# Expert outputs of a mixture-of-experts block written to a row per token and rank instead of added into accumulators

## What was changed

The routing stage now puts 32 words of place beside each row, one for each expert as with the weights: the row number `6 * token + rank`, where the rank comes from a running sum over the mask of chosen experts. A row of `xs` grows from 292 to 320 words. In the expert stage VectorE copies the word of the slot's expert into a column of integers, and GpSimd scatters the weighted rows to `ys` at those places, without an addition. Rows that are padding have places of their own behind the 24,576 real ones. The accumulators and their clearing go. The second attention reads six rows for a token where it read four accumulators: the first 512 tokens by six loads on SyncE's queue and six additions on VectorE, the others by accumulating DMAs on GpSimd's queue. The last stage reads the six rows of a token in one piece of 6 KB, folds them on VectorE and adds them to x.

```diff
@@ constants @@
-XROWS = E * CAP + P
-XW = D + E + 4
-NSUM = 4
-SROWS = B * L + P
+XROWS = E * CAP + 4 * P
+XW = D + 2 * E
+NSPARE = 4
+YROWS = B * L * TOPK + (E + NSPARE) * P
@@ attention, gpsimd @@
-            def clear(n):
-                for total in cleared:
-                    nc.gpsimd.dma_start(total[bass.ds(n * L, L), :].rearrange("(t p) d -> p t d", p=P),
-                                        zrows[:].unsqueeze(1).broadcast_to([P, TB, D])).then_inc(clear_out, 16)
-            def collect(q, i):
-                wait_alone(pool, owed_in, 16 * (NSUM * q + i))
+            def collect(q, k):
+                wait_alone(pool, owed_in, 16 * (TOPK * (q - 1) + k))
                 nc.gpsimd.dma_start(x_res[:, bass.ds(q * TB, TB), :],
-                                    owed[i][bass.ds(q * L, L), :].rearrange("(t p) d -> p t d", p=P),
+                                    chosen_rows[:, bass.ds(q * TB, TB), k, :],
                                     accum_op=ALU.add).then_inc(owed_in, 16)
...
                 for g in range(G):
-                    if more and owed and g < NSUM:
-                        collect(n + 2, g)
+                    if more and owed is not None and g < 3:
+                        collect(n + 2, 2 * g)
+                        collect(n + 2, 2 * g + 1)
...
-                clear(n)
@@ attention, sync and vector, start of the second attention @@
+            if owed is not None:
+                for k, part in enumerate(first_parts):
+                    sp.dma_start(part, chosen_rows[:, 0:TB, k, :]).then_inc(first_in, 16)
...
+                dve.wait_ge(first_in, 16 * TOPK)
+                for k, part in enumerate(first_parts):
+                    wait(dve, first_added, k)
+                    nc.vector.tensor_tensor(x_res[:, 0:TB, :], part, x_res[:, 0:TB, :], ALU.add).then_inc(first_added, 1)
@@ route, vector, place @@
+                at(nc.vector.tensor_tensor_scan(rank[:].rearrange("p t e -> p (t e)"),
+                                                keep[:].rearrange("p t e -> p (t e)"),
+                                                mask[:].rearrange("p t e -> p (t e)"), 0.0, ALU.mult, ALU.add))
...
-                nc.vector.tensor_copy(xn[p][:, :, D + E:D + E + 1].bitcast(U32),
-                                      tok[:, bass.ds(n * TB, TB)].unsqueeze(2))
+                nc.vector.tensor_tensor(xn[p][:, :, D + E:XW], rank[:],
+                                        tok[:, bass.ds(n * TB, TB)].unsqueeze(2).broadcast_to([P, TB, E]), ALU.add)
@@ experts, gpsimd @@
-            def add_rows(s_, q, j):
+            def send(s_, q, j):
+                wait_alone(pool, place_ready, s_ + 1)
                 wait_alone(pool, y_ready, s_ + 1)
-                wait_alone(pool, y_out[(q - NSUM) % NB], summed(q - NSUM, j))
-                token = xt[q % NX][:, D + E:D + E + 1].bitcast(U32)
-                nc.gpsimd.indirect_dma_start(totals[q % NSUM], bass.IndirectOffsetOnAxis(ap=token, axis=0),
-                                             y[q % NB][:], None, compute_op=ALU.add).then_inc(y_out[q % NB], 16)
+                at = place[:, q % NX:q % NX + 1]
+                nc.gpsimd.indirect_dma_start(ys_dram, bass.IndirectOffsetOnAxis(ap=at, axis=0),
+                                             y[q % NB][:], None).then_inc(y_out[q % NB], 16)
@@ experts, vector @@
+                nc.vector.tensor_copy(place[:, q % NX:q % NX + 1],
+                                      xt[q % NX][:, bass.ds(column + E, 1)]).then_inc(place_ready, 1)
...
+                columns = [None] * (U + QUAD)
                 for q in range(U):
                     s_ = U * j + q
+                    words(mybir.EngineType.DVE, 2, j, q, True, columns)
                     if not (first and q < 1):
                         turned(s_ - 1, q - 1)
-                    inner(s_, q)
+                    inner(s_, q, columns[q + QUAD])
@@ finish @@
             for q in range(B):
-                for i in range(NSUM):
-                    sp.dma_start(part[q][i][:], rows(totals[i], q)).then_inc(part_in[q], 16)
+                wait(sp, added, q - NR + 1)
+                sp.dma_start(part[q % NR][:], chosen_rows[:, q * TB:(q + 1) * TB]).then_inc(part_in[q % NR], 16)
...
-                for i in range(NSUM):
-                    wait(dve, added, NSUM * q + i)
-                    nc.vector.tensor_tensor(x, part[q][i][:], x, ALU.add).then_inc(added, 1)
+                nc.vector.tensor_tensor(y[:, :, 0:HALF, :], y[:, :, 0:HALF, :], y[:, :, HALF:TOPK, :],
+                                        ALU.add).then_inc(folded, 1)
+                dve.wait_ge(folded, HALF * q + 1)
+                for k in range(1, HALF):
+                    nc.vector.tensor_tensor(y[:, :, 0, :], y[:, :, 0, :], y[:, :, k, :], ALU.add).then_inc(folded, 1)
+                    dve.wait_ge(folded, HALF * q + k + 1)
+                nc.vector.tensor_tensor(x, y[:, :, 0, :], x, ALU.add).then_inc(added, 1)
```

More of the change, by code:

```diff
@@ L92, in attention @@
 def attention(nc, sem, decayed, x_res, ident, identb, maskb, w_dram, tab, qk_dram, m_dram,
-              cleared, owed=None, begin=None):
+              owed=None, begin=None):
     tag = "b" if decayed else "a"
@@ L293, in attention @@
         maxed = m_ready if decayed else p1_max
[L294 to L297, removed]
+        if owed is not None:
+            chosen_rows = owed[0:B * L * TOPK, :].rearrange("(t p k) d -> p t k d", p=P, k=TOPK)
+            spare = sb("spare", [P, TB, D])
+            first_parts = [pt[i][j][:].rearrange("p a (b d) -> p (a b) d", d=D) for i in range(2) for j in range(2)]
+            first_parts += [on[:], spare[:]]
+            first_in = s("first_in")
             owed_in = s("owed_in")
+            first_added = s("first_added")
         if begin:
@@ L457, in place_v @@
                                       ).then_inc(v_ready, 1)
-            def clear(n):
-                for total in cleared:
-                    nc.gpsimd.dma_start(total[bass.ds(n * L, L), :].rearrange("(t p) d -> p t d", p=P),
-                                        zrows[:].unsqueeze(1).broadcast_to([P, TB, D])).then_inc(clear_out, 16)
-            def collect(q, i):
-                wait_alone(pool, owed_in, 16 * (NSUM * q + i))
+            def collect(q, k):
+                wait_alone(pool, owed_in, 16 * (TOPK * (q - 1) + k))
                 nc.gpsimd.dma_start(x_res[:, bass.ds(q * TB, TB), :],
-                                    owed[i][bass.ds(q * L, L), :].rearrange("(t p) d -> p t d", p=P),
+                                    chosen_rows[:, bass.ds(q * TB, TB), k, :],
                                     accum_op=ALU.add).then_inc(owed_in, 16)
-            if owed:
-                for i in range(NSUM):
-                    collect(0, i)
             roots(0)
-            if owed:
-                for i in range(NSUM):
-                    collect(1, i)
+            if owed is not None:
+                for k in range(TOPK):
+                    collect(1, k)
             for g in range(G - 1):
                 place_v(0, g)
[L481 to L484, removed]
             def round_(n, more):
@@ L501, in _ @@
             place_v(B - 1, G - 1)
-            clear(B - 1)
-            pool.wait_ge(clear_out, 16 * NSUM * (B + 1))
         @block.tensor
@@ L803, in variances @@
             def variances(n):
-                if owed:
-                    dve.wait_ge(owed_in, 16 * NSUM * (n + 1))
+                if owed is not None:
+                    wait(dve, owed_in, 16 * TOPK * n)
                 for i in range(TB):
@@ L922, in _ @@
             nc.vector.nop().then_inc(x_added, 1)
+            if owed is not None:
+                dve.wait_ge(first_in, 16 * TOPK)
+                for k, part in enumerate(first_parts):
+                    wait(dve, first_added, k)
+                    nc.vector.tensor_tensor(x_res[:, 0:TB, :], part, x_res[:, 0:TB, :], ALU.add).then_inc(first_added, 1)
+                dve.wait_ge(first_added, TOPK)
             stage(ring_start, -1, "ln", 0)
@@ L968 @@
 TP = NSLOT // TQ
+assert TQ == NSPARE
 WE = DC * 2 * FI + D
@@ L998, in route @@
         xn = [sb(f"rxn{i}", [P, TB, XW]) for i in range(2)]
-        tok = sb("rtok", [P, T + 1])
+        tok = sb("rtok", [P, T])
+        pads, lim, idle = sb("pads", [P, 1 + NSPARE, E]), sb("lim", [P, TQ]), sb("idle", [P, TQ])
         xT = sb("rxT", [P, DC, L])
@@ L1013, in route @@
         idx = [sb(f"idx{i}", [P, TB, TOPK], U32) for i in range(2)]
+        keep, rank = sb("keep", [P, TB, E]), sb("rank", [P, TB, E])
         sidx = sb("sidx", [P, TQ])
@@ L1057, in route @@
         rows_mm, rows_ready = s("erows_mm"), s("erows")
-        NSTEP = 22
+        NSTEP = 23
         block = ctx.enter_context(nc.Block())
@@ L1070, in _ @@
             sp.dma_start(sidx[:], tab["sidx"]).then_inc(loaded, 16)
-            sp.dma_start(tok[:], tab["tok"]).then_inc(loaded, 16)
```

(92 more changed lines are left out.)

## What the kernel has to compute

```python
x = x + attn_a(layernorm(x))
x = x + ffn(layernorm(x))
x = x + attn_b(layernorm(x))
x = x + ffn(layernorm(x))

def ffn(x):                     # 4096 tokens, 32 experts, top 6 of them, inner size 128
    scores = sigmoid(x @ gate.T)
    topk_idx = top6_of_the_best_4_of_8_groups(scores + bias)
    tw = scores[topk_idx] / sum(scores[topk_idx]) * 2.5
    for each expert e:
        g, u = x @ gu[e][:I].T, x @ gu[e][I:].T
        acc += combine[:, e] * ((silu(g) * u) @ dn[e].T)
    return acc + shared_expert(x)
```

## Baseline

| | us |
|---|---|
| time, median of 3 (lowest, highest) | 3221.78 (3218.84, 3223.15) |
| the profiled execution's own time | 3228.63 |
| its span in the trace | 3226.7 |
| TensorE matmul busy | 2507.1 (78%) |
| TensorE weight load busy (overlaps) | 1578.3 (49%) |
| VectorE busy | 1524.5 (47%) |
| GpSimd busy | 1226.1 (38%) |
| ScalarE busy | 1177.8 (37%) |
| mean granted TensorE clock, share of full | 0.859 |

### Profiler output for the unedited kernel

The page is one execution under the profiler, slowest core; times in us unless marked ns, Lnnn a source line. Parts: engine busy times, 40 slices in busy tenths (PEclk is TensorE's granted clock), DMA queues, the critical chain, the costliest instruction groups (busy, mean ns, idle before and its releaser), DMA issues. The chain is left out here.

```text
span 3226.7 us, 55507 instructions
## 1 busy us (share of the span) xinstructions
PE 2507.1 (78%) x13700; PEld 1578.3 (49%) x13701; DVE 1524.5 (47%) x5243; ACT 1177.8 (37%) x2439; POOL 1226.1 (38%) x1044
## 2 busy tenths in 40 slices
PE   5888988976547999944798898889885663999990
PEld 3455555544435777732344454444444342777770
DVE  4555555544433444423464565456534442444444
ACT  2333333320004555540454454445450001555550
POOL 0000000017775888851001011000004774888880
PEclk7889888887678999975898898889996776999995
DMA  6344444444366999977355656554517336999998
GB/s 175 106 116 116 112 112 112 139 155 147 113 164 129 152 151 150 151 116 159 88 134 122 132 127 138 126 120 119 133 25 231 115 113 159 149 152 149 151 139 269
DMA packets 326096, 441.28 MB, mean 137 GB/s; under 512 B 39544, under 2 KB 238600, under 8 KB 325976
## 3 DMA queue, kind: packets, MB, share of 16 engines
q1 hardware_dynamic: 212320, 268.17, 32.5%
q0 software_dynamic: 109440, 167.57, 28.7%
q10 hardware_dynamic: 4224, 4.19, 0.4%
HBM read 223.08 MB, written 216.78 MB: 136 GB/s over the span
## 5 line engine op out<-in xcount | busy, mean ns | idle before, releaser
L1472 POOL DMA_INDIRECT total<-ey,ext x448 | 697.5, 1557 | 196.0 <-issue 118.2
L1500 PE MATMUL ebg<-w_exp,exT 128*128 x1792 | 481.4, 391 | 35.6 <-ACT exT L1542 24.2
L862 DVE CUSTOM_DVE_ANT_0 r_b<-r_b,dwin_b 128x512 f32<-128x512 f32 x512 | 343.9, 716 | 341.6 <-PE r_b L551 340.6
L751 ACT ACTIVATE pt_b<-s_b,sfac_b 128x512 f32<-128x512 f32 (+3 forms) x512 | 380.0, 791 | 275.9 <-PE s_b L574 275.7
L1097 POOL DMA_INDIRECT xs<-rxn,idx x384 | 372.5, 970 | 166.5 <-issue 113.8
L1500 PEld LDWEIGHTS ebg<-w_exp,exT 128*128 128x128 f32 x1792 | 302.3, 190 | 158.0 <-issue 105.9
L862 DVE CUSTOM_DVE_ANT_0 r_a<-r_a,cwin_a 128x128 f32<-128x128 f32 (+3 forms) x512 | 240.1, 514 | 217.8 <-PE r_a L551 192.4
L1551 ACT ACTIVATE ey<-eby,ext 128x256 f32<-128x256 f32 x448 | 212.6, 475 | 350.8 <-DMA total<-ey,ext 297.4
L1587 DVE COPY ehT<-ebh 128x128 f32<-128x128 f32 x448 | 130.7, 292 | 363.0 <-PE ebh L1507 363.0
L571 PE MATMUL s_b<-qst_b,kst_b 104*128 104x128 f32 (+3 forms) x1024 | 285.8, 374 | 13.2 <-DMA qst_b<-m 6.4
L551 PE MATMUL r_b<-kst_b,qst_b 96*128 96x512 f32 x512 | 200.7, 477 | 117.8 <-DMA kst_b<-qk 117.7
(11 more groups left out here) (209 smaller groups left out, 3661.2 us busy)
## 6 DMA issues: line engine op xcount, KB each, us to landing
ext<-xs SPq DMA_DIRECT2D x448, 146.0 KB
qst_b<-qk SPq DMA_DIRECT2D x128, 256.0 KB, 5.9
qst_a<-qk SPq DMA_DIRECT2D x64, 256.0 KB, 4.9
kst_a<-qk SPq DMA_DIRECT2D x64, 256.0 KB, 5.5
total<-zrows_a POOLq DMA_DIRECT2D x32, 512.0 KB, 5.4
w_exp<-in_gu SPq DMA_DIRECT2D x4, 4096.0 KB
x_res<-total POOLq DMA_DIRECT2D x32, 512.0 KB, 6.4
qk<-hi_b SPq DMA_DIRECT2D x64, 256.0 KB
```

What stands on the lines that cost most here:

```text
L751: nc.scalar.activation(pt[d % 2][pair][:, :, q0:q1], sbank[pair][:, :, q0:q1], ACT.Exp, scale=sfac[:, f, kb:kb + 1] if decayed else 1.0).t ...
L862: nc.vector.tensor_tensor_reduce(out=bank[:, 0:cols], in0=bank[:, 0:cols], in1=other, scale=1.0, scalar=LOW, op0=ALU.mult if decayed else ...
L1472: nc.gpsimd.indirect_dma_start(totals[q % NSUM], bass.IndirectOffsetOnAxis(ap=token, axis=0), y[q % NB][:], None, compute_op=ALU.add).then ...
L1500: mm = nc.tensor.matmul(bg[q % 2][:, :], xT[q % 2][:, c, :], w_exp[:, bass.ds(w + c * 2 * FI, 2 * FI)], start=c == 0, stop=c == DC - 1)
```

## Timing with the edit

New time over old: 0.9712, so faster.

The changed kernel takes 3127.86 us (median of 4 runs, 3110.71 to 3138.35) against 3220.31 us before (median of 4, 3212.08 to 3223.15). The ratio is 0.9712, with a 95% interval from 0.9656 to 0.9768. The profiled execution took 3138.35 us, with a span of 3136.8 us, so it is the slowest of its four.

What follows compares the result with a forecast made beforehand. GpSimd's scatter, DMA and TensorE were taken to run close together in the expert stages, TensorE taking over after the change. Terms -20 + 22 - 14 + 4 = -8 us gave 3214 us, between 3180 and 3248.

Steps and rivals of the forecast that it cites:

- the expert stages: Expert stages: scatter without addition stops GpSimd being a limit, TensorE takes over; 0.03 to 0.05 us on 448 slots, -20 us.
- the final sum: Last stage: must read 25.2 MB instead of 16.8, 26 us at 321 GB/s; with longer runs and deeper fold, +22 us.
- the clears, the start of the second attention and the shorter drains: Clears that go, second attention starting with parallel loads, shorter drains after the experts: estimated together at perhaps -14 us.
- the wider rows: Rows 10% wider for the padding writes: estimated to cost 4 us.
- the pace which TensorE was held able to reach: Expert stages: four slots in 7.09 us and a loop turn of 3.38 us make 1.81 us a slot for TensorE alone.
- the price of the clears: Clears that go: no figure of their own, only part of the estimate of perhaps 14 us gained.
- The feared rival: Table reads on VectorE delay TensorE's turned tiles, no gain there, final sum costs 26 us or more: 3245 us; slower 0.34.

## Looking back

### Why the prediction was wrong

The prediction was 3214 us, 8 us less than before, as the sum of four terms; the kernel came to 3127.9 us, 92 less. The direction was right, but it was the small rest of terms that nearly cancelled, and three of the four were far off, all to the side of too little gain or too much cost. In the two profiles the expert stages gave -54.2 us where -20 were forecast; the final sum +11.0 where +22 were; the clears, the start of the second attention and the shorter drains, with the gaps between the stages, together -50.4 where -14 were; the wider rows +3.7 where +4 were.

The main cause of the gain is that the scatter without addition took a limit off the expert stage. With the addition GpSimd spent 1.556 us on each scatter and 0.30 us on issue, 1.86 us a slot, and the stage went at that pace: 415.6 us for 224 slots. Taking only the addition out of the kernel before brought the scatter to 0.962 us, the stage to 390.0 us and the whole to 3156.6 us beside 3221.7, which is 65 us; 54 of them lie in the two expert stages. Halving the length of the rows with the addition kept left the 1.556 us and the 415 us as they were, though DMA's share fell from 0.98 to 0.69. So it was GpSimd's time per accumulating scatter, not the DMA engines, though they looked full. Nor was it the wait for a landing, though ScalarE's row of before named it: between 1150 and 1300 us GpSimd spent 147.3 of 150 us on scatters and their issue and waited for ScalarE for only 3.9, and the half rows landed after 3.3 us where four slots take 7.4. That fits buffers which came free late because their scatters had been issued late. The Trainium skill, DMA: Bandwidth & Descriptors, section SWDGE vs HWDGE vs iDMA, says that for DMAs issued from GpSimd software there computes a read and a write descriptor for each operation. That the cost stayed the same for 512 bytes and for 1 KB a row agrees with it; that an addition costs more than half as much again (1.556 against 0.962 us) is shown only by the runs.

The step that failed there is the pace which TensorE was held able to reach. That GpSimd would stop being the limit and TensorE take over was right: in the changed kernel ScalarE waits for TensorE. But the prediction took four slots in the trace of before (7.09 us, the first four behind a turn of the loop of 28 slots) and that turn (3.38 us) as if nothing held them, which made 1.81 us a slot and a gain of 20 us. The same trace held a better reading. The four slots end at 1258.80 us, and four slots further on it has (start us, us)

```profile
1265.72 0.27 PE L1507 MATMUL ebh<-ident,eh 128*128 128x128 f32 x1
```

so the next four slots took 6.92 us. Of the five turns between 1100 and 1370 us, 2.75 to 3.38 us long, the prediction took the longest. In the changed kernel four slots take 6.92 us and a turn 2.80, so (7 x 6.92 + 0.8) / 28 = 1.76 us a slot; from first to last scatter it is 390.0 / 223 = 1.75, where it was 415.6 / 223 = 1.86. The two expert stages gave 25.6 + 28.6 = 54 us in the profiles, not 20. What held TensorE in the stretch that was taken is not shown in full: in that turn ScalarE waited 1.20 us for a landed scatter, but the trace ascribes TensorE's own 1.27 us of idle time to no other engine.

The second step that failed is the price of the clears. They were given a share of a 14 us estimate that no row stood behind. In fact four clears went out 3 us ahead of loads that TensorE needs, in the round of the first attention that was read; TensorE stood up to 4.7 us for the keys, 29.8 us in 470, and with it fell its granted clock, to 1.2 GHz for 17.1 us in that round, around a wait of 3.79 us. Without the clears the waits add up to 7.5 us in the same stretch, and the second to fifth rounds of that attention take 72 to 75 us, where they hold no long stretch at 1.2 GHz, instead of about 78.5. Putting the clears back into the changed kernel brought the waits to 25.1 us and the time from 3127.9 to 3176.3 us. So the clears are worth between 31 us (the two profiles, 26 of them in the first attention) and 48 us (the medians). The other traces agree: the first attention reached its last addition at 686.8 to 692.9 us in all four traces with clears, and at 666.5 and 644.9 us in the two without. The Trainium skill, TensorE: Matmul & The Clock Gate, section HAM oscillation — how this bites in real kernels, tells that a TensorE that waits for DMA between its bursts loses its full clock and starts the next one at half; the wait of 3.79 us and the granted clock of 0.50 around and behind it agree.

The third is the final sum, put at +22 us for 8.4 MB more at 321 GB/s. It cost 11.0 us in the profiles. The 321 GB/s, which is 279 over a busy share of 0.87, still had the slow start and end of the stage in it; its middle ran at 346 to 388 GB/s already, and in runs of 6 KB it runs at 408 to 433. The prediction named the longer runs and gave them next to nothing. With six loads of 512 KB in runs of 1 KB in place of each load of 3 MB in runs of 6 KB, the stage took 91.9 us from last scatter to last addition instead of 79.6, so the long runs and the large loads together are worth 12.3 us; which of the two it is stays open.

Of the smaller terms, the start of the second attention was right in kind, and its share of the 14 us too small. Before, four accumulating loads of 512 KB followed one another on GpSimd's queue from 1421.39 to 1453.8 us; now six plain loads run at once and six additions of 1.23 us follow, and the first norm comes 23.6 us after the last scatter instead of 41.0. Some 5 us of that belong to the plain scatter, which alone brought 36.1. The two routing stages took 3.7 us longer, where 4 were estimated for the wider rows; whether the rows' width or VectorE's added work there did it was not tried. The feared rival, that VectorE's copy and table reads would hold TensorE up, did not come: the kernel before with only the addition removed, which has neither, ran its expert stages in 390.0 and 389.5 us, the changed kernel in 390.0 and 389.1.

The terms do not close to better than some 20 us. From the plain scatter alone (3156.6 us) the other parts would give -31 to -48 for the clears, -12 for the start, +14 for the final sum, and -4 for the gaps and the routing together, so -33 to -50, where 29 were measured. The changed kernel's own runs spread over 28 us, in part for what is told at the end.

### What to carry to other kernels

When several resources look full at the same pace, a stretch of the trace in which one of them seems free may still be held; compare several such stretches, take the shortest that recurs, and treat a pace from a single one as an upper bound on the time a step needs. A busy share of 0.98 on the DMA engines did not make them the limit; what tells is a size that can be halved for one suspect alone. Background DMA that nothing waits for can still cost much where it goes out just ahead of loads that TensorE waits for, since here the wait was paid a second time in granted clock.

### What the runs showed of the hardware

An indirect DMA of 128 rows cost GpSimd 0.96 us without an addition, for rows of 1,024 to 1,280 bytes, and 1.556 us with one, whether the rows were 512 bytes or 1 KB. In the DMA engines the addition cost still more. Share of the 16 engines of GpSimd's queue between 1150 and 1300 us (packets, MB, share), before and with the plain scatter alone in it:

```profile
q0 software_dynamic: 11525, 10.50, 65.0%
```
```profile
q0 software_dynamic: 4096, 11.15, 21.1%
```

For about the same bytes the addition took three times the engine time.

The granted clock can stay low far longer than the 17.1 us around the wait of 3.79 us in the kernel before. Windows of the changed kernel's first attention (us, the busy time and instructions of TensorE, its weight loads, VectorE, ScalarE and GpSimd, then granted clock, DMA share and GB/s):

```profile
384.90:425.90 41.00, 37.98 (x220) 22.33 (x216) 20.22 (x71) 14.93 (x26) 0.81 (x2) 1.00 0.39 103
425.90:477.10 51.20, 50.93 (x214) 28.64 (x217) 28.21 (x105) 15.08 (x23) 1.76 (x3) 0.50 0.29 63
477.10:541.90 64.80, 58.92 (x371) 33.46 (x363) 37.71 (x143) 25.81 (x42) 1.21 (x4) 1.00 0.36 91
```

After a wait of only 1.21 us for the keys, at 422 to 423 us, TensorE was at 1.2 GHz for 51.2 us, nearly all of them busy, and that round took 88.6 us where its neighbours took 72. It happened once in this profile and once in the one with the clears put back (a round of 88.5 us), and not in that of the kernel with the final sum in 1 KB pieces, whose first attention took 644.9 us. What sets it off is open. Against the neighbouring rounds it cost some 16 us here and 10 there, which goes some way to account for the 28 us between the changed kernel's runs.
